# Expert up projection with weight chunks stationary and tokens moving, in a gated attention and mixture-of-experts kernel

## The edit

The operands of the up projection change places. Before, a chunk of the transposed tokens (128 x 128) was loaded as weights and 512 columns of `w1` moved. After, a 128 x 128 chunk of `w1` is loaded and the 128 tokens move, once for each of four column chunks of each side. Gate and up values then lie in their banks with features on the partitions, as the down projection needs them, so the transposes of `act`, their bank and their semaphore are gone. `act` becomes a ring of three buffers that the splitting steps read directly. TensorE waits for the readers of banks 0 and 2 in their own right.

```diff
--- before.py
+++ after.py
@@ -131,7 +131,7 @@
         spare = spare[:, TOPK * NT * NB:]
         bge = spare[:, 0:NB * E].rearrange("p (b e) -> p b e", e=E)
         bnm = spare[:, NB * E:2 * NB * E].rearrange("p (b e) -> p b e", e=E)
-        act = spare[:, 2 * NB * E:2 * NB * E + F]
+        acts = [half[:, :, :].rearrange("p k t -> p (k t)").bitcast(f32)[:, a * F:(a + 1) * F] for half, a in ((hTh, 0), (hTh, 1), (hTl, 0))]
         logit = sb("logit", [P, NT, E])
         top = sb("top", [P, NT, 8])
         topi = sb("topi", [P, NT, 8], u32)
@@ -215,8 +215,8 @@
         xg_in = [sem(f"xg_in{i}") for i in range(3)]
         xT_done, xh_ready, xl_ready, gate_done, up_done, silu_ready, act_ready = (
             sem(n) for n in ("xgT_done", "xh_ready", "xl_ready", "gate_done", "up_done", "silu_ready", "act_ready"))
-        aT_done, ah_ready, al_ready, y_done, yhi_ready, y_ready, y_added = (
-            sem(n) for n in ("aT_done", "ah_ready", "al_ready", "y_done", "yhi_ready", "y_ready", "y_added"))
+        ah_ready, al_ready, y_done, yhi_ready, y_ready, y_added = (
+            sem(n) for n in ("ah_ready", "al_ready", "y_done", "yhi_ready", "y_ready", "y_added"))
 
         SIM_BANK = (0, 1, 5, 7)
         G_BANK, U_BANK, Y_BANK = (0, 1, 3), (2, 7, 4), (3, 4, 7)
@@ -724,14 +724,14 @@
                     step()
 
 
-            def mult(i):
+            def mult(i, s):
                 dve.wait_ge(silu_ready, i + 1)
                 dve.wait_ge(up_done, i + 1)
-                dve.scalar_tensor_tensor(act[:, :], bank[2][:, :], act_f[:, bass.ds(i, 1)], sg, ALU.mult, ALU.mult).then_inc(act_ready, 1)
-
-            def a_low(i):
+                dve.scalar_tensor_tensor(acts[s], bank[2][:, :], act_f[:, bass.ds(i, 1)], sg, ALU.mult, ALU.mult).then_inc(act_ready, 1)
+
+            def a_low(i, s):
                 dve.wait_ge(ah_ready, i + 1)
-                dve.scalar_tensor_tensor(aTl, aTh, -LOW, bank[6][:, :], ALU.mult, ALU.add).then_inc(al_ready, 1)
+                dve.scalar_tensor_tensor(aTl, aTh, -LOW, acts[s], ALU.mult, ALU.add).then_inc(al_ready, 1)
 
             def y_sum(i, s, added):
                 dve.wait_ge(yhi_ready, i + 1)
@@ -740,24 +740,24 @@
                 dve.scalar_tensor_tensor(ysb[s], bank[Y_BANK[s]][:, D:2 * D], y_fl[:, bass.ds(i, 1)], yhi[s],
                                          ALU.mult, ALU.add).then_inc(y_ready, 1)
 
-            mult(0)
+            mult(0, 0)
             for i in range(1, 4):
                 x_low(i + 1, (i + 1) % 3)
-                a_low(i - 1)
-                mult(i)
+                a_low(i - 1, (i - 1) % 3)
+                mult(i, i % 3)
                 y_sum(i - 1, (i - 1) % 3, None)
             with dve.Fori(1, (NB - 2) // 3) as j:
                 for u in range(3):
                     i = j * 3 + (u + 1)
                     x_low(i + 1, (u + 2) % 3)
-                    a_low(i - 1)
-                    mult(i)
+                    a_low(i - 1, u)
+                    mult(i, (u + 1) % 3)
                     y_sum(i - 1, u, (i - 3) * 16)
             i = NB - 1
-            a_low(i - 1)
-            mult(i)
+            a_low(i - 1, (i - 1) % 3)
+            mult(i, i % 3)
             y_sum(i - 1, (i - 1) % 3, 16 * (i - 3))
-            a_low(i)
+            a_low(i, i % 3)
             y_sum(i, i % 3, 16 * (i - 2))
 
         @block.scalar
@@ -860,9 +860,9 @@
                 se.wait_ge(gate_done, i + 1)
                 se.activation(sg, bank[0][:, :], ACT.Silu, scale=silu_f[:, bass.ds(i, 1)]).then_inc(silu_ready, 1)
 
-            def a_high(i):
-                se.wait_ge(aT_done, i + 1)
-                se.activation(aTh, bank[6][:, :], ACT.Copy, scale=1.0 / LOW).then_inc(ah_ready, 1)
+            def a_high(i, s):
+                se.wait_ge(act_ready, i + 1)
+                se.activation(aTh, acts[s], ACT.Copy, scale=1.0 / LOW).then_inc(ah_ready, 1)
 
             def y_high(i, s):
                 se.wait_ge(y_done, i + 1)
@@ -876,13 +876,13 @@
                 for u in range(3):
                     i = j * 3 + (u + 1)
                     x_high(i + 1, (u + 2) % 3)
-                    a_high(i - 1)
+                    a_high(i - 1, u)
                     silu(i)
                     y_high(i - 1, u)
-            a_high(NB - 2)
+            a_high(NB - 2, (NB - 2) % 3)
             silu(NB - 1)
             y_high(NB - 2, (NB - 2) % 3)
-            a_high(NB - 1)
+            a_high(NB - 1, (NB - 1) % 3)
             y_high(NB - 1, (NB - 1) % 3)
 
         @block.tensor
@@ -1058,25 +1058,24 @@
             pe.wait_ge(low1_ready, KC * E)
             pe.wait_ge(sact_ready, 2 * SC)
 
-            def up_side(i, s, e, side):
+            def up_side(i, s, e, side, busy=True):
                 if side == 0:
                     pe.wait_ge(xl_ready, i + 1)
-                for k in range(KC):
-                    for x_, w_ in ((xTh, w1h), (xTh, w1l), (xTl, w1h)):
-                        last = pe.matmul(bank[(0, 2)[side]][:, :], x_[s][:, k * P:(k + 1) * P],
-                                         w_[:, bass.ds(e, 1), k, side * F:(side + 1) * F].rearrange("p a f -> p (a f)"),
-                                         start=(k == 0 and x_ is xTh and w_ is w1h), stop=(k == KC - 1 and x_ is xTl))
+                if busy:
+                    pe.wait_ge((silu_ready, act_ready)[side], i)
+                for c in range(FC):
+                    at = side * F + c * P
+                    for k in range(KC):
+                        for w_, x_ in ((w1h, xTh), (w1h, xTl), (w1l, xTh)):
+                            last = pe.matmul(bank[(0, 2)[side]][:, c * P:(c + 1) * P],
+                                             w_[:, bass.ds(e, 1), k, at:at + P].rearrange("p a f -> p (a f)"),
+                                             x_[s][:, k * P:(k + 1) * P],
+                                             start=(k == 0 and w_ is w1h and x_ is xTh), stop=(k == KC - 1 and w_ is w1l))
                 last.then_inc((gate_done, up_done)[side], 1)
 
-            def up(i, s, e):
-                up_side(i, s, e, 0)
-                up_side(i, s, e, 1)
-
-            def trans_a(i):
-                pe.wait_ge(act_ready, i + 1)
-                for c in range(FC):
-                    last = pe.transpose(bank[6][:, c * P:(c + 1) * P], act[:, c * P:(c + 1) * P], ident[:, :])
-                last.then_inc(aT_done, 1)
+            def up(i, s, e, busy=True):
+                up_side(i, s, e, 0, busy)
+                up_side(i, s, e, 1, busy)
 
             def down(i, s, e, free):
                 pe.wait_ge(al_ready, i + 1)
@@ -1096,12 +1095,11 @@
                 return pe.value_load(bexpi[0:1, bass.ds(i, 1)], min_val=0, max_val=E - 1)
 
 
-            up(0, 0, expert_of(0))
+            up(0, 0, expert_of(0), False)
             pe.wait_ge(low2_ready, E)
             pe.wait_ge(sum_ready, NT)
             for i in range(1, 4):
                 trans_x(i + 1, (i + 1) % 3, 16 * ((i + 1) // 3 + 1))
-                trans_a(i - 1)
                 up(i, i % 3, expert_of(i))
                 down(i - 1, (i - 1) % 3, expert_of(i - 1), None)
             with pe.Fori(1, (NB - 2) // 3) as j:
@@ -1121,10 +1118,8 @@
                     down(i - 1, u, e_down, i - 3)
                     e_down, e_up = e_up, e_next
             i = NB - 1
-            trans_a(i - 1)
             up(i, i % 3, expert_of(i))
             down(i - 1, (i - 1) % 3, expert_of(i - 1), i - 3)
-            trans_a(i)
             down(i, i % 3, expert_of(i), i - 2)
```

## What the kernel has to compute

```python
x = x + tanh(g_xattn[0]) * _L0_xattn_ref(_layernorm(x, axis=-1), ctx_512, ...)
x = x + tanh(g_ffn[0]) * _L0_ffn_ref(_layernorm(x, axis=-1), router_w, w1, w2, w_gate, w_up, w_down)
return x

def moe_forward(hidden_states, router_w, w1, w2, w_gate, w_up, w_down):
    # 1024 tokens of 256; E = 8 experts, TOPK = 2; w1 (8, 256, 1024), w2 (8, 512, 256)
    x = hidden_states.reshape(-1, h)
    top_logits, top_indices = jax.lax.top_k(x @ router_w, TOPK)
    scores = jax.nn.softmax(top_logits, axis=-1)
    ...
    for e in range(E):
        mask = (expert_ids == e)[:, None]
        f1 = permuted * mask @ w1[e]
        g, u = jnp.split(f1, 2, axis=-1)
        act = jax.nn.silu(g) * u
        out = out + jnp.where(mask, act @ w2[e], 0.0)
    ...
    shared = jax.nn.silu(x @ w_gate) * (x @ w_up) @ w_down
    return (combined + shared).reshape(b, s, h)
```

## Baseline

| | |
|---|---|
| median of 3 runs | 270.24 us (268.07 to 273.94) |
| span of the profiled execution | 270.1 us |
| TensorE matmul busy | 220.5 us (82%), 1215 instructions |
| TensorE weight load busy | 137.6 us (51%), 1217 instructions |
| VectorE, ScalarE, GpSimd busy | 174.4, 124.0, 110.8 us |
| chain that ended last | PE 47%, DVE 27%, DMA 13%, issue 5% |

### Profiler output for the unedited kernel

One profiled execution on the slowest core, in us unless ns is written; L12 is line 12 of the kernel. 1 busy time (PEld: TensorE's weight loads), 2 busy tenths in 40 slices (PEclk: granted clock), 3 DMA queues, 4 the chain that ended last, 5 costly groups with the idle time before them and its releaser, 6 DMA issues.

```text
span 270.1 us, 4087 instructions
## 1 busy us (share of the span) xinstructions
PE 220.5 (82%) x1215; PEld 137.6 (51%) x1217; DVE 174.4 (65%) x439; ACT 124.0 (46%) x197; POOL 110.8 (41%) x85
## 2 busy tenths in 40 slices
PE   6971061799999994997489699999999999999950
PEld 2641020465546861543378367666665665657530
DVE  3578999799498999999429844544435454444430
ACT  1327370759588464666540233534344353443420
POOL 5005547002325323253634335563645546363422
PEclk9995568699799998899959999999999999999995
DMA  5799500202616704255700204333242423324131
GB/s 159 245 359 403 199 2 0 78 0 80 224 54 190 225 10 155 78 183 192 226 5 0 97 22 58 61 56 62 41 76 39 62 55 48 69 39 58 19 41 19
DMA packets 17550, 26.93 MB, mean 100 GB/s; under 512 B 2018, under 2 KB 13666, under 8 KB 17538
## 3 DMA queue, kind: packets, MB, share of 16 engines
q1 hardware_dynamic: 13122, 20.74, 23.1%
q0 software_dynamic: 4416, 6.03, 13.8%
HBM read 21.39 MB, written 5.37 MB: 99 GB/s over the span
## 4 chain that ended last, share of the span: by engine, by line
PE 47%; DVE 27%; DMA 13%; issue 5%; SPq 2%; POOL 2%; ACT 2%; POOLq 1%; DVEq 0%; ACTq 0%
PE bank L1066 19%; PE bank L1088 6%; DMA out_rows<-stage,rows 5%; DMA w1l<-in_wg 4%; DVE w1l L417 4%; PE bank L1078 3%; PE bank L1091 3%; DMA mid<-h_rows,rows 3%; PE bank L1020 2%; PE bank L1021 2%; PE bank L1022 2%; PE bank L997 2%; PE bank L1034 2%; DVE mid L484 2%; POOL w2l L351 2%
## 5 line engine op out<-in xcount | busy, mean ns | idle before, releaser
L1066 PE MATMUL bank<-w1h,mid 128*128 x184 | 59.3, 379 | 0.8 <-DVE mid L691 0.7
L369 POOL DMA_INDIRECT out_rows<-stage,rows x23 | 36.5, 1588 | 49.0 <-DVE stage L740 46.1
L730 DVE SCALAR_TENSOR_TENSOR xT_sb<-bank,act_f,sg 128x512 f32<-128x512 f32 x23 | 17.3, 751 | 30.2 <-PE bank L1066 30.2
L1066 PE MATMUL bank<-w1l,mid 128*128 x92 | 34.9, 379 | 0.0
L869 ACT ACTIVATE stage<-bank,y_f 128x256 f32<-128x256 f32 x23 | 10.9, 475 | 45.5 <-PE bank L1091 45.5
L1034 PE MATMUL bank<-wd_sb,early 128*128 128x256 f32 x128 | 31.6, 404 | 0.0
L351 POOL TENSOR_TENSOR w2l<-stage,w2h 128x1024 f16<-128x1024 f32 x8 | 17.0, 2126 | 32.4 <-DVE w2h L422 32.4
L349 POOL TENSOR_TENSOR stage<-stage,wscale 128x1024 f32<-128x1024 f32 x8 | 15.2, 1899 | 35.5 <-DVE wscale L405 35.5
L740 DVE SCALAR_TENSOR_TENSOR stage<-bank,y_fl,stage 128x256 f32<-128x256 f32 x23 | 11.1, 484 | 27.8 <-DMA out_rows<-stage,rows 16.3
L1066 PEld LDWEIGHTS bank<-w1h,mid 128*128 128x128 f16 x184 | 18.0, 98 | 21.6 <-issue 3.8
L342 POOL DMA_INDIRECT mid<-h_rows,rows x23 | 22.8, 992 | 11.5 <-issue 6.3
(11 more groups left out here) (188 smaller groups left out, 392.8 us busy)
## 6 DMA issues: line engine op xcount, KB each, us to landing
stage<-in_w SPq DMA_DIRECT2D x24, 512.0 KB, 4.2
xT_sb<-in_xT SPq DMA_DIRECT2D x2, 512.0 KB, 5.1
x_sb<-in_x SPq DMA_DIRECT2D x2, 512.0 KB, 6.1
w1l<-in_wg SPq DMA_DIRECT2D x1, 1024.0 KB, 11.6
w1l<-in_wu SPq DMA_DIRECT2D x1, 1024.0 KB, 13.5
wd_sb<-in_wd SPq DMA_DIRECT2D x1, 1024.0 KB, 13.1
h_rows<-xT_sb SPq DMA_DIRECT2D x2, 512.0 KB, 2.9
out_rows<-x_sb SPq DMA_DIRECT2D x2, 512.0 KB, 5.7
```

The lines of the kernel that those rows point to most:

```text
L369: pool.indirect_dma_start(out=out, out_offset=bass.IndirectOffsetOnAxis(ap=rows[:, b:b + 1], axis=0), in_=ysb[b % 3], in_offset=None, comp ...
L730: dve.scalar_tensor_tensor(act[:, :], bank[2][:, :], act_f[:, bass.ds(i, 1)], sg, ALU.mult, ALU.mult).then_inc(act_ready, 1)
L1066: last = pe.matmul(bank[(0, 2)[side]][:, :], x_[s][:, k * P:(k + 1) * P], w_[:, bass.ds(e, 1), k, side * F:(side + 1) * F].rearrange("p a ...
```

## Expected

TensorE's sequencer was taken to bound the blocks: at 6.15 us instead of 4.70, 22 blocks add 32 us to 270.2, giving 302 us (283 to 324); first up projection adds under 1 us, last block saves about 0.5.

## On the chip

The edit cost 14.1% of the run time.

The changed kernel took 307.89 us (median of 4 runs, 306.0 to 312.87), the kernel before 269.44 us beside it (4 runs). The ratio is 1.141, with a 95% interval from 1.134 to 1.147: 38 us slower. The profiled execution is the longest of the four, a slow one (312.87 us, span 311.1 us), so its sums lie some us above the median.

A forecast was written before the change was run, and what follows sets the result against it.

The forecast's parts named there:

- The main cause: Up projection: TensorE's sequencer needs 4.2 to 5.0 us for pairs and address computations, against 2.59 us of streaming, and becomes the limit.
- The array's own time: Up projection: streaming stays at 2.59 us for a block, 0.054 us for each small matmul.
- The size of a pair: Up projection: each weight load with its matmul takes the sequencer 62 to 79 ns, 48 pairs a block.
- the head start: TensorE's sequencer running ahead of the array can't hide a lasting shortage; a block grows by 1.6 to 2.4 us before savings.
- took back 0.1 us: Down projection: the sequencer's lead there gives back about 0.1 us for a block.
- The scatters' floor: Output scatters land 3.8 us after issue, one after the other, letting only about 0.25 of 0.44 us saved through.
- the case that the sequencer keeps pace: Up projection stays at 2.59 us, the block loses 0.44 us, kernel takes 264.5 us; faster by over 2% had chance 0.07.
- The lower clock: TensorE's array, half idle, might be granted the lower clock, making the kernel longer still; no size given.

The follow-up runs named there:

- tokens_stay_in_quarters: The kernel before, tokens still loaded as weights and activation transposes kept, with each 512 moving columns of w1 cut into four pieces of 128; 307.94 us.
- computed_without_reads: The changed kernel with TensorE taking the expert from the loop counter in blocks 4 to 21, address computations kept, reads of the expert's number gone; 290.13 us.
- no_transposes_alone: The changed kernel with the up projection of the kernel before, so only the activation transposes are gone, new ring and waits kept; 265.96 us.

## Review

### Why the prediction was right, and where terms of it were wrong

The prediction was 302 us (283 to 324), slower with a chance of 0.88. The kernel took 307.89 us, the kernel before 269.44 us beside it.

**The main cause, as forecast, is TensorE's sequencer.** Its records have two computations, of 46 ns and 32 ns, for each weight chunk (128 x 128 of w1), and the change needs 16 chunks for a block where 4 slices did before: 368 + 368 computations in the trace instead of 92 + 92, in 23 blocks. With the addresses of the up projection known at compile time, and everything else as in the changed kernel, it took 266.14 us. With the old roles of the operands but w1 moved in pieces of 128 columns it took 307.94 us, as long as the changed kernel. So neither the small matmuls nor the exchange of the operands costs the 38 us, but the number of pieces that each need an address at run time. The chunks in the trace show it: 0.17 us (3 x 0.056) while there is a lead, 0.24 us when it is used up, of which 0.078 us are the two computations. Of the 41.8 us between 266.14 and 307.89 us the computations are 24.0 and the reads of the expert's number, which they uncover, 17.8.

**The array's own time was read rightly.** The prediction took 0.054 us for a small matmul, 2.59 us over 48. A stream of weight loads and matmuls of 128 columns runs at 1.34/24 = 0.056 us each where the addresses don't hold it up (`tokens_stay_in_quarters`), against 2.59/12 = 0.216 us for a matmul of 512 columns before, and a whole up projection took 2.73 us with fixed addresses.

**The size of a pair was set too high.** The prediction took 62 to 79 ns of the sequencer for a weight load with its matmul, and so 4.2 to 5.0 us for an up projection. Measured: 3.40 to 3.84 us for an up projection that no read stops. The upper figure came from the last down projection of the kernel before, where a group of two pairs with both computations took 0.237 us. The changed kernel's chunks, with three pairs, take the same 0.24 us without a lead. In the run with the computations but without the reads a down projection's groups of two pairs do so too, though two such matmuls took only 2 x 0.109 = 0.218 us in the kernel before (0.87 us for eight):

```profile
203.37 0.10 PEld L1087 LDWEIGHTS bank<-w2h,stage 128*128 128x128 f16 x1
...
203.61 0.10 PEld L1087 LDWEIGHTS bank<-w2h,stage 128*128 128x128 f16 x1
```

So the third pair took no time of its own: what counted was the chunk with its computations, not the pair. 16 chunks of 0.24 us make 3.8 us, and a price for each of 48 pairs counted every third one too much. What fills the 0.16 us of a chunk beside the two computations is not shown.

The prediction also said that the head start can't hide a lasting shortage. It does hide part of it in many blocks: behind the address computations of a down projection the sequencer goes on to those of the next up projection while the last matmuls and the transposes of the tokens still run (two chunks' computations from 208.1 to 208.5 us, the first weight load at 208.55 us), and the first chunks go at 0.17 us. And the down projection, from which the prediction took back 0.1 us, lost instead: without a lead its first eight matmuls took 1.10 us instead of 0.87. With the computations but without the reads a block took (282.2 - 160.4)/22 = 5.54 us, not 6.15.

**The reads of the expert's number were left out.** The prediction has no term for them. The kernel reads the number from SBUF into a register four times in a turn of three blocks. Before, two reads in mid projection kept the sequencer from 211.5 to 212.9 us and lengthened the up projection by 0.16 us only. Now they stop the array for 1.56 to 1.76 us. At the head of the loop, where one more read stands, it stops for 0.64 to 0.73 us in most turns, after 0.22 to 0.31 us before. With the reads taken out of the loop and every computation kept the kernel took 290.13 us, so they are worth 17.8 us by the medians, or 20.0 us if each is counted from the kernel before beside it (271.69 and 269.44 us). The lead that hid them was lost twice. The computations use it up: while the two reads ran, 6 weight loads started in the kernel before (211.57 to 212.54 us), 16 with fixed addresses and none in the changed kernel. And what is handed out ahead lasts a quarter as long, 0.056 us for each matmul instead of 0.216. That the computations matter more is shown by the kernel with fixed addresses, which keeps the reads and the short matmuls and was stopped for 0.38 us at most from 205 to 222 us.

The reads are from SBUF, and the median record of one is 302 ns (34 reads, before and after alike); with their addresses, range checks and the gaps, two of them keep the sequencer for 1.4 us before the change and 1.6 us after.

The errors went in opposite directions: 0.6 us too much for the computations of a block, and the reads left out, 6.49 - 5.54 = 0.95 us by the profiled executions and 17.8/22 = 0.8 us by the medians. They nearly cancel, so that the total was closer than its terms is luck.

**The scatters' floor was read rightly.** The scatters are the indirect DMAs that add each block's result to the output, and the prediction let only part of a saving on TensorE through them. With only the transposes of the activation removed and the old up projection kept the kernel took 265.96 us against 270.55, not the 9.7 us less that 22 x 0.44 us would give. The scatters, each of which waits for the one before, follow at 4.58 us, where the kernel before took 4.70 us for a block, so whatever brings TensorE's block below that is lost. The prediction named 264.5 us for the case that the sequencer keeps pace.

**The lower clock came, in stretches, but cost little.** In the changed kernel the array stopped for 1.56 us from 217.00 us, at a granted clock of 1.00. After it had run again for 2 us came a stretch of lower clock, 220.5 to 222.5 us, at 0.50 (stretch, its length, busy time of PE, PEld, DVE, ACT and POOL, then the granted clock, the DMA share and GB/s):

```profile
220.50:222.50 2.00, 2.00 (x12) 1.33 (x10) 0.75 (x1) 0.00 (x0) 0.00 (x0) 0.50 0.00 0
```

In this turn of three blocks, eight matmuls of the down projection took 1.81 us instead of 1.10, four more 0.85 instead of 0.44, and the transposes of the tokens 0.43 instead of 0.22: 1.3 us. But the up projection behind them then ran without a stop, in 3.34 us. The next turn has a stop of 1.73 us and no such stretch (eight matmuls in 1.10 us), and its second up projection took 4.29 us:

```profile
242.34 1.57 PE bank L1070 x24
243.91 0.69 issue
244.60 2.03 PE bank L1070 x24
```

The turns took 19.86 us (214.63 to 234.49) and 19.53 us (to 254.02), so between them the stretch cost 0.3 us. With the reads taken out a turn took 16.16 us (204.68 to 220.84), and the granted clock was 1.00 from 180 to 260 us. The kernel with the old roles of the operands and w1 in pieces of 128 columns had the same stops, 1.40 to 1.66 us once in a turn, at a granted clock of 1.00 from 150 to 290 us, and took the same time. So most of what the reads cost is stops; the exact shares of stop and clock stay open.

### What to carry to other kernels

Where an operand is addressed through a register, count the distinct offsets for each unit of work. Here each new one came with two computations on TensorE's sequencer (78 ns of the 0.24 us that a chunk of three matmuls took, against 0.17 us where nothing was to be computed), and the quarters of a slice didn't share them: 368 + 368 in the records with four pieces, 92 + 92 with whole slices. A kernel in which reads into registers cost next to nothing may only be hiding them behind long matmuls that were handed out before: here two reads of 1.4 us together cost 0.16 us beside matmuls of 512 columns (0.216 us each), and a stop of 1.56 us once these were cut in four. Before a TensorE saving is counted, look for the serial chain beside it: here the scatters let 4.6 of 9.7 us through.

### What the runs showed of the hardware that was not expected

- Without a lead a chunk took 0.24 us with two pairs of weight load and matmul (203.37 to 203.61 us in `computed_without_reads`) and with three (205.00 to 205.24 us in the changed kernel).
- A register that doesn't change took nearly all of the computations away: with one expert for all blocks the 368 + 368 of the up projection shrank to 16 + 16, and 48 pairs at run-time addresses ran in step with the scatters, 266.71 us.
- Two reads from SBUF into registers occupied the sequencer for 1.4 us (211.5 to 212.9) in the kernel before and 1.6 us (216.8 to 218.4) in the changed one, though a read alone is recorded with 0.30 us in the median.
- Scatters of 128 rows that wait for one another followed at 4.58 us (`no_transposes_alone`), 3.7 to 3.8 us until one landed and about 0.8 us until the next started.
